# Two graph layers on one core: three more groups of edges counted instead of gathered in the first layer

**Trace summary.** One profiled execution on the slowest core, in us unless ns is written; L12 is line 12 of the kernel. 1 busy time (PEld: TensorE's weight loads), 2 busy tenths in 40 slices (PEclk: granted clock), 3 DMA queues, 4 the chain that ended last, 5 costly groups with the idle time before them and its releaser, 6 DMA issues.

```text
span 3171.2 us, 47631 instructions
## 1 busy us (share of the span) xinstructions
PE 2380.2 (75%) x15502; PEld 2200.4 (69%) x15502; DVE 1364.8 (43%) x3891; ACT 704.8 (22%) x1536; POOL 2341.5 (74%) x2357
## 2 busy tenths in 40 slices
PE   2789999999999755556666666667676777878888
PEld 1578899999999655555566566666666766767766
DVE  7766666666775311111222223333332335444453
ACT  5766555545442200000000000000000000000101
POOL 3777777777777577777777777777777777777774
PEclk8899999999999877777787788888888888999999
DMA  7333444444444433333333333334333334334432
GB/s 220 116 114 112 122 119 124 127 117 122 129 125 122 135 115 102 103 103 108 108 108 108 108 108 111 109 108 116 111 111 110 114 111 115 114 115 116 121 114 77
DMA packets 172539, 368.67 MB, mean 116 GB/s; under 512 B 43323, under 2 KB 96505, under 8 KB 172290
## 3 DMA queue, kind: packets, MB, share of 16 engines
q0 software_dynamic: 112512, 307.12, 33.9%
q1 hardware_dynamic: 59100, 56.09, 5.6%
q10 hardware_dynamic: 678, 2.40, 0.3%
HBM read 338.16 MB, written 27.27 MB: 115 GB/s over the span
## 4 chain that ended last, share of the span: by engine, by line
POOL 47%; issue 15%; PE 2%; DVE 1%; DVEq 1%; DMA 1%; ACT 0%; ACTq 0%
POOL rows L665 47%; PE psum L1538 1%; DVEq L1243 1%; DMA rest_rows<-x 0%; DVE big L1253 0%; PE psum L1510 0%; DMA rows<-h_rows,src_idx 0%; PE psum L1532 0%; DVE onehot L1119 0%; DVEq L1253 0%; DVE onehot L1128 0%; DVE stats L1185 0%; DVE x L1183 0%; DVEq L1250 0%; PE psum L1469 0%
## 5 line engine op out<-in xcount | busy, mean ns | idle before, releaser
L665 POOL DMA_INDIRECT rows<-h_rows,src_idx x2342 | 2324.0, 992 | 764.8 <-issue 707.9
L1510 PE MATMUL psum<-onehot,rows 128*128 128x128 f32 x6252 | 1043.4, 337 | 638.0 <-DMA rows<-h_rows,src_idx 579.1
L1510 PEld LDWEIGHTS psum<-onehot,rows 128*128 128x128 f32 x6252 | 978.5, 246 | 707.9 <-DMA rows<-h_rows,src_idx 610.3
L1253 DVE TENSOR_TENSOR big<-big,psum 128x128 f32 x1628 | 395.5, 285 | 1132.8 <-PE psum L1510 971.9
L1449 PE MATMUL psum<-onehot,rows 128*128 128x80 f32 x3116 | 455.1, 271 | 40.4 <-DMA rows<-h_rows,src_idx 40.3
L1449 PEld LDWEIGHTS psum<-onehot,rows 128*128 128x128 f32 x3116 | 433.2, 197 | 65.2 <-DMA rows<-h_rows,src_idx 49.4
L1432 PE MATMUL psum<-big 128*128 128x128 f32 x2744 | 412.9, 279 | 8.8 <-DVE big L1091 8.8
L1432 PEld LDWEIGHTS psum<-big 128*128 128x128 f32 x2744 | 394.6, 194 | 23.3 <-DVE big L1091 9.8
L1538 PE MATMUL psum<-big 128*128 128x256 f32 x1568 | 348.1, 381 | 0.0
L1538 PEld LDWEIGHTS psum<-big 128*128 128x128 f32 x1568 | 299.7, 191 | 40.5
L1420 PE MATMUL psum<-e_key,e_node 128*128 128x490 f16 x784 | 279.3, 389 | 55.6 <-ACT e_node L765 25.0
(11 more groups left out here) (113 smaller groups left out, 776.5 us busy)
## 6 DMA issues: line engine op xcount, KB each, us to landing
rows<-h_rows,src_idx POOLq DMA_INDIRECT x2342
h_rows<-h SPq DMA_DIRECT2D x49, 128.0 KB
rest_rows<-x SPq DMA_DIRECT2D x49, 128.0 KB
big<-h_rows SPq DMA_DIRECT2D x49, 128.0 KB
big<-rest_rows SPq DMA_DIRECT2D x49, 128.0 KB, 2.9
rows<-in_x_dram SPq DMA_DIRECT2D x12, 512.0 KB, 9.1
h_rows<-big SPq DMA_DIRECT2D x12, 512.0 KB, 5.5
x_in<-in_x_dram SPq DMA_DIRECT2D x48, 128.0 KB
```

Source lines behind the costliest of these rows:

```text
L665: pool.indirect_dma_start(out=rows[:, b, k], out_offset=None, in_=table, in_offset=bass.IndirectOffsetOnAxis(ap=of[:, k:k + 1], axis=0),). ...
L1253: last = nc.vector.tensor_tensor(cols, cols, bank[BINS[n % 4]][:, c * P:(c + 1) * P].rearrange("p (r w) -> p r w", r=R), ALU.add)
L1510: last = nc.tensor.matmul(bank[BINS[n % 4]][:, c * P:(c + 1) * P], rows[:, b, k, c * P:(c + 1) * P], onehot[:, seq % 2, k], start=k == a, ...
```

**Timings so far.**

| what | before |
|---|---|
| time, median of 3 | 3174.47 us (3170.32 to 3177.3) |
| the profiled execution: time, span | 3173.16 us, 3171.2 us |
| TensorE (PE) busy | 2380.2 us (75%) |
| GpSimd (POOL) busy | 2341.5 us (74%) |
| VectorE (DVE), ScalarE (ACT) busy | 1364.8 us (43%), 704.8 us (22%) |
| chain that ended last, largest shares | POOL 47%, issue 15% |
| gathers (`L665`), in both layers | 2342 |

**Computes.**

```python
h = relu(layernorm(x))
agg = segment_sum(h[src], dst, 6250)                 # first layer: plain sum
x = x + relu(((1 + eps) * h + agg) @ W1 + b1) @ W2 + b2
h = relu(layernorm(x))
hx = einsum('ni,rio->rno', h, weight)                # second layer: 8 edge types
agg = segment_sum(hx[edge_type, src], dst, 6250)
x = x + agg * 0.5**0.5 + h_bias + (h @ loop_weight) * 0.5**0.5
```

**Change tried.**

`HG` goes from 98 to 101: the counted edges end at tile 808 and not 784, with a region of bins of a single tile for the new ones, and the gathered groups are 95. The number of slots, `KT * (PRE + NR)` with `PRE` = 2, goes from 800 to 776. The lists of offsets are made for three super groups in a slot and not two, a small list moves to another buffer for room, and the split of `local` follows the new border.

```diff
-    HG = GB
+    HG = GB + 3
     HT = HG * KT
     NR = NG - HG
...
-    REGIONS = (... (470, 666, 2), (666, 784, 1))
+    REGIONS = (... (470, 666, 2), (666, 784, 1), (784, HT, 1))
...
-        drift, steps = spare(1, SIDE + 2 * NBIN, NSUP)[0:1], spare(1, SIDE + 2 * NBIN + NSUP, NG)[0:1]
-        assert SIDE + 2 * NBIN + NSUP + NG <= CCOLS and 6 * GE <= CCOLS
+        drift, steps = spare(1, SIDE + 2 * NBIN, NSUP)[0:1], agg[0:1].rearrange("p c n -> p (c n)")[:, 0:NG]
+        assert SIDE + 2 * NBIN + NSUP <= CCOLS and NG <= D and 6 * GE <= CCOLS
...
-                    if a >= HG:
-                        last = nc.vector.tensor_tensor(local[:, a - HG:z - HG], dst_all[:, a:z],
-                                                       of.broadcast_to([P, NG // 4, KT]), ALU.subtract)
+                    if z > HG:
+                        w = max(a, HG)
+                        last = nc.vector.tensor_tensor(local[:, w - HG:z - HG], dst_all[:, w:z],
+                                                       of[:, w - a:].broadcast_to([P, z - w, KT]), ALU.subtract)
...
                 if 7 <= s <= 13:
-                    for i in range(2 * s - 13, min(2 * s - 11, NSUP)):
+                    for i in range(3 * s - 20, min(3 * s - 17, NSUP)):
                         offsets(i)
```

More of the change, by code:

```diff
@@ L144, in gnn_program @@
     assert (NT - 1) % ST == 0 and KEYS <= 512 and W <= SLACK and NOWHERE > N + W
-    REGIONS = ((0, 184, 8), (184, 250, 6), (250, 362, 4), (362, 392, 3), (392, 470, 3), (470, 666, 2), (666, 784, 1))
+    REGIONS = ((0, 184, 8), (184, 250, 6), (250, 362, 4), (362, 392, 3), (392, 470, 3), (470, 666, 2), (666, 784, 1), (784, HT, 1))
     bins, supers = hot_layout(N, E, REGIONS, WD, WB)
```

**Effect.** Change in run time: +0.25%.

The changed kernel takes 3182.73 us (median of 20 runs, 3171.22 to 3190.42) against 3175.14 us before (20 runs, 3170.32 to 3180.71): ratio 1.0025, 95% interval 1.0016 to 1.0033. It is slower by some 8 us, though it issues 24 gathers fewer. The profiled execution spans 3182.9 us.

What follows compares the result with a forecast made beforehand. The prediction took GpSimd and TensorE as balanced limits of the first layer, the rest unchanged. Between 5 us less (TensorE, 978 us) and 31 less (GpSimd, 952 us) it took 10: 3164 us, range 3147 to 3181.

Steps and rivals of the forecast that it cites:

- Both engines near their limit: First layer: GpSimd issues a gather every 1.293 us, TensorE is busy 709.6 of 750 us, so the two are balanced.
- 18 us more work for TensorE: First layer: 22 us more dense instructions and 6 us more counting matmuls, less 10 us for tiles no longer scattered.
- Of its 40 us of idle time per 750: TensorE, first layer: 17.5 us of gather waits vanish, about 30 us of other idle stays; phase 978 us, 5 less.
- 10 us and not 5: Gain taken for the first layer, between 5 us (other idle time kept) and 31 us (it is squeezed out too).
- 930 busy of 983 us: TensorE's busy time in the first layer's counting phase before the change; 948 us with the added work.
- The sentence on the other side: First layer: TensorE keeps its idle time, GpSimd stalls, single-tile bins add 15 us: 3184 us; chance of slower 0.16.
- VectorE "has room": First layer: VectorE, busy 484 of 750 us, has room for 24 tiles more.

**Why the prediction was wrong.**

The prediction forecast 3164 us, about 10 us faster, in a range of 3147 to 3181; the kernel took 3182.7 us, 8 us slower. The main cause: fewer gathers stop helping once TensorE's sequence of instructions sets the pace, and late in the first layer of the changed kernel it does. There TensorE's stalls for VectorE reach the end time. They come before counting matmuls: the counts of a bin (one tile of edges, or several) must be taken out by VectorE, the evacuation, before TensorE can start the bin after the next, and the bins of the late tiles hold a single tile. With bins of two tiles from tile 666 on, the changed kernel took 3148.1 us, 34 us less; the kernel before, with the same bins, took only 8 us less; and between these two the change makes the kernel 17 us faster. So the change itself gains, and the single-tile bins, which cost 8 us before it and 34 us after it, turn that into a loss.

- **Both engines near their limit: right.** GpSimd's waits for TensorE went from 15.1 to 60.5 us, which used up the 30.8 us of gathers saved and 14.6 more. With 24 gathers put back on GpSimd alone, the changed kernel rose by only 11 us, not 31.
- **18 us more work for TensorE: right in kind, too small.** Busy time over the phase rose by 23.5 us. As many dense matmuls as the change adds cost 11 to 13 us when put on the kernel before alone, and gave back 17.5 us when taken out of the changed kernel.
- **The step that failed: "Of its 40 us of idle time per 750, 17.5 are waits for gathers, which vanish; the rest, about 30 us over the phase, I keep".** Its sum for TensorE was 18 us more work less 23 us of waits for gathers, so 5 us shorter. Measured over the phase: 23.5 us more work less 11.6 us of idle time, so 11.9 us longer. The waits for gathers fell by 22.2 us (40.3 to 18.1), much as forecast. The rest did not keep: it rose by 10.6 us, 9.4 of them before counting matmuls, in waits for an evacuation (10.8 to 20.2 us). The likely reason, argued from this and not tested alone: while TensorE now and then waits for a gather, VectorE gets ahead; when it waits for no gather, more of its counts run into the evacuation of the bin two before. The other 5.5 us of the miss are the work set too small.
- **From there the prediction went the wrong way.** It took 10 us and not 5, because more idle time might be squeezed out. It had also carried TensorE's share of 300 to 1050 us over the whole phase, 930 busy of 983 us; the trace of before has 897.5 us busy in the 983 us from 66 us on. The sum uses only differences, so this moved it little, but it hid 33 us of idle time.
- **The clock was left out.** In two stretches with nearly the same work, 3664 TensorE instructions took 477.8 us with single-tile bins at a granted clock of 0.98, and 3670 took 447.3 us with bins of two at 1.00. 17.0 us of the difference are idle time and 13.5 are longer busy time. A clock 0.02 higher over 478 us can give up to 10 us of that. Whether the bins caused this is open: from 66 to 400 us, where all bins are the same, the same two kernels had 0.93 and 0.91, the other way round. In the like stretch of the kernel before the clock was 0.99.
- **The sentence on the other side was right in mechanism, and near in size**: GpSimd stalls on its three row buffers, and single-tile bins in a chain with TensorE add 15 us, for 3184 us in all. With only the 12 new pairs of tiles in bins of two, the changed kernel took 12 us less, with some 5 us of noise either way. It was given a chance of 0.16. Its signs were in the trace of before, once that is cut by time: from 900 to 1060 us GpSimd already waited 7.4 of its 15.1 us for TensorE, and from 700 to 1060 us TensorE's waits for gathers were 2.7 us and for evacuations 15. The slack was early, the limit late. What the sentence lacked is that 22 of the 34 us hang on single-tile bins that were there before.
- **VectorE "has room": misread.** It was busy 484 of 750 us, and 494 after, and yet TensorE waited for it. In the timeline what delays an evacuation is what VectorE does ahead of it in the same order, one-hots for a gathered group (0.82 us) or the steps of a node tile. Bins of two take away both evacuations and load (311 to 270 us busy in the two stretches), so the runs don't separate when VectorE works from how much.

**What to carry to other kernels.**

Moving work from one engine to another pays only up to the point where the receiver sets the pace, and at that point the receiver's small waits for third engines, which cost little while it also waited for the giver, come into the sum: here 8 us before the change and 34 us after it. Add busy time and *all* stalls, by stretches of time and not over the phase, and ask of each stall whether it hid behind the wait that the change removes. Where two engines pass a buffer back and forth with only two copies, fewer handovers can be worth more than less work: here 71 evacuations fewer gave 34 us, 98 dense matmuls fewer 17.5 us.

**What the runs showed of the hardware.**

TensorE's granted clock moved between the stretches of one kernel and between kernels: in the stretch of 478 us with 27.2 us of idle time, whose waits for evacuations before counts were 2.1 us at most, it was 0.98, and in nearly the same work with 10.2 us of idle time it was 1.00. Full and half speed are the two levels, so 0.98 is some 4% of the time at 1.2 GHz. The Trainium skill, page "TensorE: Matmul & The Clock Gate", section "A second HAM failure mode: psum-queue depth-cycling", tells of a kernel in which TensorE "micro-idles between MM groups" while it cycles through banks, and the clock goes up and down between the two levels. The trace agrees that the clock goes down and up again (in slices of 40 us the changed kernel has 0.96, then 1.00 three times, then 0.96 from 560 to 760 us). That short stalls are what lowers it, no run here shows, and some rows speak against it: from 66 to 400 us, with the same bins, the changed kernel had 0.93 and the one with bins of two 0.91; from 560 to 600 us the changed kernel had 0.96 with TensorE busy 37.33 us of 40, from 760 to 800 us 1.00 with 36.15 us; and the kernel before with bins of two showed 0.98 from 560 to 820 us though TensorE waited only 0.7 us before its counts from 560 to 1040 us.

From the start of one gather to the next, GpSimd took 1.27 to 1.28 us wherever it didn't wait for TensorE: in the first layer, beside a TensorE that is 95% busy (before, 750 us less 8.9 us of waits for 580; after, 750 less 49.0 for 551), as in the second, with one 59% busy (200 us for 157).
